# Norm products ahead of the first expert tile, reciprocal in two halves, earlier normalisation of the next x

## What was changed

On TensorE the eight norm products go ahead of expert tile 0 (they stood behind tile 2). On VectorE the normalisation of the next x, then norm and the first half of the reciprocal, go ahead of tile 0's product; the second half goes between tiles 1 and 2. On ScalarE `inv_half` goes between the two kvw copies. The semaphore of inv counts two steps for each batch.

```diff
 # TensorE
-                expert_tiles(b, (0,))
-                if exists(b):
-                    wait(pe, s_gsb, b, G_BANKS, G_BANKS, G_BANKS * NB)
...
-                expert_tiles(b, (1, 2))
                 if exists(b):
                     wait(pe, s_ksum, b, 1, 1, NB)
...
                     last.then_inc(s_n, 1)
+                expert_tiles(b, (0,))
+                if exists(b):
+                    wait(pe, s_gsb, b, G_BANKS, G_BANKS, G_BANKS * NB)
+                    for i in range(2):
+                        for j in range(4):
+                            last = pe.transpose(ps[:, OUT + i, tile(j)], g_sb[:, 4 * i + j, 0:D], ident[:])
+                        last.then_inc(s_gt, 1)
+                expert_tiles(b, (1, 2))
 # ScalarE
                         act.copy(kvw[:, 4 * n:4 * n + 4, :],
                                  ps[:, ring_bank("kvw", n), :].rearrange("p (j d) -> p j d", j=4)).then_inc(s_kva, 1)
-                    wait(act, s_inv, b, 1, 1, NB)
-                    wait(act, s_ipk, b, 1, 0, NB)
-                    act.activation(inv_half[:], inv[:], ACT.Identity, scale=low[:, 0:1]).then_inc(s_ihalf, 1)
+                        if n == 0:
+                            wait(act, s_inv, b, 2, 2, 2 * NB)
+                            wait(act, s_ipk, b, 1, 0, NB)
+                            act.activation(inv_half[:], inv[:], ACT.Identity, scale=low[:, 0:1]).then_inc(s_ihalf, 1)
 # VectorE
-                experts_tile(b, 0)
                 if exists(nxt):
                     wait(dve, s_rstd3, nxt, 1, 1, NB)
...
                     last.then_inc(s_xn3, 1)
-                experts_tile(b, 1)
-                experts_tile(b, 2)
                 if exists(b):
                     wait(dve, s_n, b, 1, 1, NB)
-                    wait(dve, s_inv, b, 1, 0, NB)
+                    wait(dve, s_inv, b, 2, 0, 2 * NB)
                     dve.tensor_scalar(norm[:], ps[:, NORM, :], 1e-6, None, ALU.add).then_inc(s_norm, 1)
                     wait(dve, s_norm, b, 1, 1, NB)
                     wait(dve, s_ipk, b, 1, 0, NB)
-                    dve.reciprocal(inv[:], norm[:]).then_inc(s_inv, 1)
+                    dve.reciprocal(inv[:, 0:SEQ // 2], norm[:, 0:SEQ // 2]).then_inc(s_inv, 1)
+                experts_tile(b, 0)
+                experts_tile(b, 1)
+                if exists(b):
+                    dve.reciprocal(inv[:, SEQ // 2:], norm[:, SEQ // 2:]).then_inc(s_inv, 1)
+                experts_tile(b, 2)
+                if exists(b):
                     wait(dve, s_ihalf, b, 1, 1, NB)
```

More of the change, by code:

```diff
@@ L1525, in body @@
                     last.then_inc(s_cps, 1)
+                if exists(b):
+                    wait(pe, s_ksum, b, 1, 1, NB)
+                    wait(pe, s_q, b, 8, 8, 8 * NB)
+                    for j in range(PAIRS):
+                        rows = slice(LOG_ROWS * (j % 4), LOG_ROWS * (j % 4 + 1))
+                        last = pe.matmul(ps[rows, NORM, :], ksum[:, j, :], phi_q[:, j, :], start=(j < 4),
+                                         stop=(j >= 4), skip_group_check=True)
+                    last.then_inc(s_n, 1)
                 expert_tiles(b, (0,))
```

## The computation

```python
# second layer's attention
phi_q, phi_k = relu(q @ RF), relu(k @ RF)
kv = einsum('bhnr,bhnd->bhrd', phi_k, v)
out = einsum('bhnr,bhrd->bhnd', phi_q, kv)
k_sum = phi_k.sum(axis=2)
normalizer = einsum('bhnr,bhr->bhn', phi_q, k_sum)[..., None] + 1e-6
out = (out / normalizer) @ W_out + b_out
# second layer's FFN: silu(x wg) * (x wu) * comb, times wd, summed over the experts
x = x + attn(layernorm(x));  x = x + ffn(layernorm(x))
```

## Where the time went without the edit

| what | before |
|---|---|
| median of 3 runs | 1943.6 us |
| the profiled execution | 1944.9 us, span 1943.2 us |
| TensorE matmul busy | 1794.4 us (92%) |
| VectorE busy | 1364.1 us (70%) |
| ScalarE (ACT) busy | 987.9 us (51%) |
| GpSimd (POOL) busy | 653.2 us (34%) |
| h products of VectorE (L1711) | 80, mean 691 ns |
| norm products (L1540), in the chain that ended last | 2% of the span |
| reciprocal (L1815), in the same chain | 3% of the span |

### One profiled run, no edit

One profiled execution on the slowest core, in us unless ns is written; L12 is line 12 of the kernel. 1 busy time (PEld: TensorE's weight loads), 2 busy tenths in 40 slices (PEclk: granted clock), 3 DMA queues, 4 the chain that ended last, 5 costly groups with the idle time before them and its releaser, 6 DMA issues. The chain is left out here.

```text
span 1943.2 us, 41787 instructions
## 1 busy us (share of the span) xinstructions
PE 1794.4 (92%) x11920; PEld 1326.9 (68%) x11920; DVE 1364.1 (70%) x3338; ACT 987.9 (51%) x1887; POOL 653.2 (34%) x825
## 2 busy tenths in 40 slices
PE   3999999999999999968999869999999999999996
PEld 2565665566556665547899857777777777777775
DVE  6888888888888888747644346666666666666665
ACT  1555555555555555535444335555555555555552
POOL 2222222222222222216666533333333333333311
PEclk9999999999999999979999979999999999999998
DMA  2561122221222222205533300000000000000000
GB/s 87 151 198 55 58 65 65 65 62 61 64 65 65 65 65 65 91 1 173 184 90 90 94 28 7 12 11 11 11 11 11 11 11 11 11 11 11 11 6 11
DMA packets 106335, 105.52 MB, mean 54 GB/s; under 512 B 13576, under 2 KB 76424, under 8 KB 106024
## 3 DMA queue, kind: packets, MB, share of 16 engines
q1 hardware_dynamic: 102184, 96.44, 16.6%
q0 software_dynamic: 4096, 8.40, 1.4%
HBM read 58.58 MB, written 46.14 MB: 54 GB/s over the span
## 5 line engine op out<-in xcount | busy, mean ns | idle before, releaser
L523 ACT ACTIVATE probs<-ps_b 128x512 f32<-128x512 f32 (+1 forms) x704 | 364.1, 561 | 346.6 <-PE ps_b L336 339.2
L639 DVE TENSOR_REDUCE neg_part<-ps_a 128x4 f32<-128x512 f32 x640 | 407.6, 684 | 29.3 <-PE ps_a L315 27.7
L778 POOL TENSOR_SCALAR_AFFINE_SELECT probs<-probs 128x512 f32<-128x512 f32 x256 | 163.7, 640 | 564.0 <-ACT probs L523 564.0
L315 PE MATMUL ps_a<-k_z,q_pk 128*128 128x512 f32 x640 | 314.6, 495 | 10.5 <-DVE neg_part L639 10.5
L336 PE MATMUL ps_b<-q_max,k_z 128*128 128x512 f32 (+3 forms) x1024 | 287.3, 336 | 6.4 <-ACT probs L523 5.8
L336 PEld LDWEIGHTS ps_b<-q_max,k_z 128*128 128x128 f32 x1024 | 182.7, 189 | 72.2 <-ACT probs L523 51.3
L352 PE MATMUL ps_o<-probs,v_pk 128*32 128x512 f32 (+3 forms) x2048 | 191.8, 446 | 0.0
L315 PEld LDWEIGHTS ps_a<-k_z,q_pk 128*128 128x128 f32 x640 | 123.4, 193 | 52.1 <-DVE neg_part L639 33.8
L1517 PE MATMUL ps<-xn,phi_k 128*128 128x130 f32 x1024 | 118.5, 276 | 0.0
L1517 PEld LDWEIGHTS ps<-xn,phi_k 128*128 128x128 f32 x1024 | 116.0, 191 | 0.1
L1398 POOL TENSOR_TENSOR qn_lo<-phi_q,qn_hi 128x512 fp32r<-128x512 f32 x64 | 93.8, 1478 | 63.1 <-ACT qn_hi L1615 61.9
(11 more groups left out here) (287 smaller groups left out, 3988.5 us busy)
## 6 DMA issues: line engine op xcount, KB each, us to landing
k_z<-k_scratch SPq DMA_DIRECT2D x256, 48.0 KB
q_pk<-q_scratch SPq DMA_DIRECT2D x256, 48.0 KB
k_scratch<-kq_hi SPq DMA_DIRECT2D x32, 256.0 KB, 2.9
q_scratch<-kq_hi SPq DMA_DIRECT2D x32, 256.0 KB, 3.1
x_sorted<-zeros SPq DMA_DIRECT2D x12, 512.0 KB, 4.8
x_in<-x_sorted SPq DMA_DIRECT2D x24, 256.0 KB, 2.8
y_sorted<-y_go SPq DMA_DIRECT2D x24, 256.0 KB, 2.4
k_scratch<-kq_lo SPq DMA_DIRECT2D x16, 256.0 KB, 2.9
```

Source lines behind the costliest of these rows:

```text
L315: pe.matmul(bank, q_pk[:, ga, s * P:(s + 1) * P], k_z[:, ga, :, kb * P:(kb + 1) * P], start=kb > s, stop=True, skip_group_check=True).then ...
L523: act.activation(probs[:, s % 2, h0:h0 + heads, 0:n], ps_b[score_bank(B_BANKS, UNITS, g, u)][:, 0:heads * n].rearrange("p (h c) -> p h c", ...
L639: dve.tensor_reduce(neg_part[:, ga % 2, s, :, kb], ps_a[score_bank(A_BANKS, BLOCKS, ga, k)][:].rearrange("p (h c) -> p h c", h=GH), AX.X, ...
L778: pool.affine_select(out=diag, in_=diag, compare_op=ALU.is_ge, fill=0.0, base=0, pattern=[[0, GH], [-1, P]], channel_multiplier=1).then_in ...
```

## A guess before measuring

TensorE was taken as nearly always busy, standing where a chain through ACT and DVE is late. Of 1.25 us of waits removed, 0.5 us a batch stays, 7 us over 15 batches: 1936.5 us, range 1927 to 1946.

## Measured

The edit hardly moved the run time (-0.46%).

The changed kernel takes 1934.4 us (median of 6 runs, 1930.3 to 1938.8), against 1944.8 us for the kernel before (6 runs, 1939.3 to 1947.0). The ratio is 0.9954, 95% interval 0.9934 to 0.9974: about 9 us, a small but clear gain (the two medians, by themselves, are 10.4 us apart). The profiled execution took 1936.8 us, with a span of 1935.2 us.

The account below looks back on a forecast made before the run.

Parts of the forecast that it names:

- a term left without a name: VectorE from inv_pk's end (1548.0) to tile 4's (1551.3): 3.3 us, with only about 0.7 us an operation stated.
- TensorE would stand about 0.6 us for ksum: TensorE issues the comb transposes by 1535.69, but ksum is ready only at 1536.26: a new wait of about 0.6 us.
- The norm products would push tile 0's silu back and expose ScalarE's table load: Norm products (1.9 us) push tile 0 back 2.5 us; the 1.28 us load follows gate 0's wait, unhidden; silu 0 1541.1.
- Tile 1's h at 1544.2, the second half until 1545.9: On VectorE, h of tile 1 comes at 1544.2, then the reciprocal's second half (1.7 us) ends at 1545.9.
- Gate 3 would wait 0.7 us: On TensorE, gate 3 needs a bank freed by tile 2's first VectorE product at 1546.6, and waits 0.7 us.
- inv_pk ends at 1548.0, tiles 3 and 4, at about 0.7 us an operation, at 1551.3: VectorE's last part: tile 2 ends 1547.3, inv_pk 1548.0, tiles 3 and 4 1551.3, at about 0.7 us an operation.
- The fourth inv product would start 0.5 us earlier: On TensorE, the fourth inv product starts at 1551.35 instead of 1551.84; over 15 batches 0.5 us is 7 us.
- Of 1.25 us of TensorE's waits removed, 0.5 us stay as gain: TensorE's waits at the fourth comb product (1.0 us) and next product (about 0.25 us) go; new waits leave 0.5 us.
- What follows the fourth inv product would move along: Down products, inv products and low halves hang on the fourth inv product's start and move with it.
- The way to slower: GpSimd's ksum stretched 0.5 us, gate 3 held 0.3 us more: batch 0.3 us longer, kernel 1948 us; slower: 0.14.

## Afterwards

### Why the prediction was right, and where it was off

**The main cause.** The change gained about 9 us (ratio 0.9954) because it moved half of VectorE's reciprocal out of the way of the products of tiles 3 and 4 and into time in which VectorE was idle. The last of these products on VectorE decides when the fourth inv product may start, and everything behind that takes the same 13.7 us. Before, VectorE idled 4.7 us waiting for silu 0, ScalarE's first silu of the batch, and later did the whole 3.35 us reciprocal in one piece between tiles 2 and 3. After, the first half (and norm) run in that idle time, and the start of the fourth inv product comes 0.72 us earlier in each of 15 batches. Two runs of the kernel before show that VectorE's string set the pace there. With half of the reciprocal left out (that half of inv left at 1.0), 1.60 us less of VectorE made the batch 1.60 us shorter, and the kernel took 1918.0 us against 1941.6 us. With ScalarE's inv_half moved behind silu 3, TensorE's 1.0 us wait for silu 3 was gone, 0.8 us came back as a wait for silu 4, and its up product of tile 4 started 0.48 us earlier; yet the batch stayed at 48.92 us and the ratio to before was 1.0001.

In the changed kernel it is no longer VectorE alone. TensorE waits 0.47 us for ksum, 0.30 us at gate 3 (the gate product of tile 3) for VectorE, and 0.22 us ahead of the fourth inv product, and VectorE waits 0.76 us for TensorE's products of tile 3. In the changed kernel and three variants of it the stretch up to the fourth inv product, less TensorE's waits, is 33.5 us each, so its length follows these waits. That is an account of four traces; a run that takes one of the waits away without putting in another was not made.

**Forecast 1936.5 us and 0.5 us a batch; measured 1934.4 us and 0.73 us a batch.** The sum followed the right engines and rightly took a small part of the waits for the gain, but its last part does not add up, and a term left without a name came near the truth by luck. Step by step:

- *TensorE would stand about 0.6 us for ksum.* It stood 0.47 us. The prediction counted this among the waits that are "put in", as a price. The runs do not settle that price: with the norm products behind tile 0's gate and up, which fills this wait, the up product of tile 1 waited 0.59 us for h of tile 0 instead, and the batch became 0.12 us longer.
- *The norm products would push tile 0's silu back and expose ScalarE's table load.* Right: the load follows the wait for gate 0 (idle 2.67 us, then the load of 1.28 us, then silu), and silu 0 ended at 1541.12 in the times of the batch before (to which 2.69 us are added from the trace after), forecast 1541.1. The first half of the reciprocal was done by then, at 1540.88.
- *Tile 1's h at 1544.2, the second half until 1545.9.* In the same times they were 1544.03 and 1545.69, 0.2 us early; silu 1 had come 0.1 us early (1542.59, forecast 1542.7).
- *Gate 3 would wait 0.7 us.* It waited 0.30 us. Gate 3 started at 1546.29 instead of 1546.6, because VectorE was early, and TensorE reached it 0.1 us later than reckoned.
- *inv_pk ends at 1548.0, tiles 3 and 4, at about 0.7 us an operation, at 1551.3.* Four operations of 0.7 us from 1548.0 end at 1550.8, not at 1551.3; by its own terms the prediction should have said 1.0 us gained and not 0.5. In the trace inv_pk ended at 1547.56 and tile 4 at 1551.06, 3.5 us later: 2.7 us of work, and 0.76 us in which VectorE waited for TensorE's products of tile 3. The prediction names no such wait, so that its 3.3 us came near is luck.
- *The fourth inv product would start 0.5 us earlier.* It was 0.72 us.
- *Of 1.25 us of TensorE's waits removed, 0.5 us stay as gain.* The number was near, but the way of speaking misled: the waits had no price of their own while VectorE's string was as long. With TensorE's last up product 0.48 us earlier and VectorE as it was, nothing was gained; with 1.60 us less of VectorE, 1.60 us were gained, more than the waits.
- *What follows the fourth inv product would move along.* Right: it took 13.72 us before and 13.71 us after.
- *The way to slower: ksum stretched by VectorE's normalisations beside it.* It took 0.32 us beside them, against 0.31 us alone. The second reciprocal half did hold gate 3, by less than feared.

The parts, by the trace: with the reciprocal whole the rest of the change gives 0.35 us a batch, and the split adds 0.38 us. With the normalisation of the next x put back behind tile 0 the batch is 0.16 us longer than in the changed kernel; this part is not to be added to the other two. The place of inv_half between the kvw copies was not run alone, nor can VectorE's new order be run with the norm products in their old place: VectorE would wait for norm ahead of tile 0, and TensorE's up product of tile 1 needs the bank that tile 0 frees. So the move on TensorE is what makes VectorE's order possible; that it must be ahead of tile 0 and not behind it the runs do not show (0.12 us a batch by the trace, no difference by the times).

TensorE's matmuls were busy 33.4 of 34.5 us in the stretch that the change shortened, 97%, and yet waits of TensorE that sum to 1.0 us are still in it. The Trainium skill, "Perfetto Trace Analysis", section "Identifying the Most-Contended Engine", says that the busy share of matmuls is no good measure of how near TensorE is to its limit. The runs here agree: with half of the reciprocal left out the same products, in the same order, took 33.61 us instead of the 35.21 us of the kernel before, at 33.29 us busy against 33.87: at a busy share of 96% there were 1.60 us to be had.

### What to carry to other kernels

When an in-order engine on one side idles early and is the last to arrive later, move its independent work into the early idle time, and cut long instructions so that none of them holds back what the other engine needs next. Don't price a wait by its length: take it away alone, or shorten the instruction string that ends last, and see which of the two moves the period. When the string has become shorter, look again: the other engine may be the one that is waited for. And add the terms of a forecast up once more; a remainder without a name is a wait that nobody has looked at. In a pipelined loop compare the period in the trace, cut at the point of joining; 0.1 us a batch is visible there, while the runs of the whole kernel scatter by several us.

### What the runs showed of the hardware

The reciprocal costs by its width and splits nearly without loss: 3.35 us for 512 columns, 1.75 and 1.74 us for 256 each, so the cut costs 0.14 us. It is about five times as long as the tensor_scalar of the same 512 columns ahead of it (0.69 us).

ScalarE's load of the activation table stands behind the semaphore wait of the activation that needs it, so it isn't hidden in the idle time before: ScalarE idled 2.67 us, then loaded for 1.28 us, then ran silu 0. The Trainium skill, "ScalarE: Activation LUTs", section "What ACT_TABLE_LOAD costs", gives 1283 ns for the load, which all 32 loads of the second layer agree with, and 1380 ns of drain more. The trace shows no such drain where it could be seen: in the kernel before ScalarE's copy of comb_t ends at 1536.55 us, the load starts at 1536.70 and silu at 1537.99, so all that stands between copy and silu is 1.44 us. The measurement decides here.
